# Attention features moved beside the QKV products, and an attention stage by tiles of 128 tokens

## The diff under test

The two stages before routing are written anew. The first, `feature_phase`, sweeps the blocks twice: K and V products in the first sweep, Q products in the second, one product of 128x512 in each slot. The normalised activations are stored to DRAM in the first sweep and loaded again in the second. Rotation, norm, feature product and sine of a tile follow its product some slots later, between the products of others (LAG = 6). The swapped halves come by a DMA from SBUF to SBUF. The norms of four tiles are gathered in eight partitions, where root and reciprocal are taken once, and are spread to 128 partitions through DRAM before the rotated tile is scaled. Features and V go to DRAM. The output weights are split into high and low parts at the end of this stage. The second, `attention_phase`, goes by tiles of 128 tokens: the scores of tile t, the whole output product of tile t-1, the contexts of tile t. K features are laid out by ScalarE, scores alternate between the two halves of the rows, and the output bias is added by VectorE and no longer by a product. Both stages are written out without device loops. Routing and feed-forward are not touched.

```diff
-def project_phase(nc, x, w_qkv_t, b_qk, identity, same_head, qk_scratch, v_scratch):
...
-def mix_phase(nc, x, qk_scratch, v_scratch, cos_t, sin_t, features, phase, v_bias, own_token, w_o_t, o_bias,
-              bias_signs, router, router_bias, out, score_out, scale_out):
...
+def feature_phase(nc, x, w_qkv_t, b_qk, identity, head_sums, cos_t, sin_t, features, phase, v_bias, w_o_t, h_scratch,
+                  norm_scratch, feat_scratch, v_scratch, region_a, held):
...
+    BATCH = 4
+    LAG = 6
+    MM_BANKS, STAGES, SWAPS, TURNS, RAWS = 3, 7, 3, 4, 4
...
+        def tile_of(g):
+            if not 0 <= g < ALL:
+                return None
+            if g >= SWEEP:
+                return A_TILES + g - SWEEP
+            return g // SLOTS * K_TILES + g % SLOTS if g % SLOTS < K_TILES else None
...
+            def swap_halves(n):
+                b = n % SWAPS
+                sp.wait_ge(staged, n + 1)
+                if n >= SWAPS:
+                    sp.wait_ge(rot_done, n - SWAPS + 1)
+                for at in range(0, P, ROTARY_SHIFT):
+                    other = at ^ ROTARY_SHIFT
+                    sp.dma_start(swap[b][at:at + ROTARY_SHIFT, :], stage[n % STAGES][other:other + ROTARY_SHIFT, :]).then_inc(swapped[b], 16)
+            def store_h(bk, k):
+                sp.wait_ge(lo_done, TILES * (bk + 1))
+                for j, half in enumerate((h_hi, h_lo)):
+                    sp.dma_start(h_scratch[bk, j, :, k, :], half[bk % 2][:, k, :].bitcast(F32)).then_inc(h_stored, 16)
+            def load_h(bk, k):
+                sp.wait_ge(mm_done, SWEEP + SLOTS * (bk - 1))
+                sp.wait_ge(h_stored, 32 * KT * min(blocks, blocks - 1 + bk))
+                for j, half in enumerate((h_hi, h_lo)):
+                    sp.dma_start(half[bk % 2][:, k, :].bitcast(F32), h_scratch[bk, j, :, k, :]).then_inc(h_loaded, 16)
...
+            def store_norms(q):
+                sp.wait_ge(bounded, q + 1)
+                sp.dma_start(norm_scratch[q], inverse[q % 2][0:2 * BATCH, :]).then_inc(norm_stored, 16)
+            def spread_norms(q):
+                sp.wait_ge(norm_stored, 16 * (q + 1))
+                for j in range(BATCH):
+                    if q:
+                        sp.wait_ge(scaled, BATCH * (q - 1) + j + 1)
+                    src = norm_scratch[q, 2 * j:2 * j + 2, :].unsqueeze(1).to_broadcast([2, HEAD, TOK_BLOCK])
+                    sp.dma_start(spread[j][:], src).then_inc(spread_in[j], 16)
+            def store_feature(e):
+                sp.wait_ge(sin_done, e + 1)
+                dst = feat_scratch[e // SLOTS % blocks, e // SWEEP * KV_HEADS + e % SLOTS]
+                sp.dma_start(dst, turns[e % TURNS][:]).then_inc(feat_stored[e % TURNS], 16)
...
+            def rotate(n):
+                st, sw, bb = stage[n % STAGES], swap[n % SWAPS], block_of(n)
+                dve.wait_ge(cs_in[bb % 2], 32 * (bb // 2 + 1))
+                dve.wait_ge(swapped[n % SWAPS], 64 * (n // SWAPS + 1))
+                nc.vector.tensor_tensor(st[:], st[:], cs[bb % 2][:, 0, :], ALU.mult).then_inc(cos_done, 1)
+                dve.wait_ge(sine_done, n + 1)
+                dve.wait_ge(cos_done, n + 1)
+                nc.vector.tensor_tensor(st[:], st[:], sw[:], ALU.add).then_inc(rot_done, 1)
+            def invert(q):
+                inv = inverse[q % 2][0:2 * BATCH, :]
+                dve.wait_ge(rooted, q + 1)
+                nc.vector.reciprocal(inv, inv).then_inc(inverted, 1)
+                dve.wait_ge(inverted, q + 1)
+                nc.vector.tensor_scalar(inv, inv, 1e6, None, ALU.min).then_inc(bounded, 1)
+            def scale(n):
+                dve.wait_ge(spread_in[n % BATCH], 16 * (n // BATCH + 1))
+                dve.wait_ge(rot_done, n + 1)
+                nc.vector.tensor_tensor(stage[n % STAGES][:], stage[n % STAGES][:], spread[n % BATCH][:], ALU.mult).then_inc(scaled, 1)
...
+            for g in range(ALL + LAG + 2):
+                if v_of(g - 1) is not None:
+                    add_v_bias(g - 1, v_of(g - 1))
+                if front_at(g) is not None:
+                    measure(front_at(g))
+                if tile_of(g - 2) is not None:
+                    rotate(tile_of(g - 2))
+                if front_at(g) is not None:
+                    normalise(front_at(g))
+                if 0 <= g - LAG - 1 < ALL:
+                    fraction(g - LAG - 1)
+                if batch_at(g - 1) is not None:
+                    invert(batch_at(g - 1))
+                for i in pieces_at(g):
+                    low_piece(i)
+                if front_at(g - 1) is not None:
+                    low(front_at(g - 1))
+                if 0 <= g - LAG < ALL and (g - LAG >= SWEEP or g % 2 == 0):
+                    scale(tile_of_unit(g - LAG))
...
+            def root(q):
+                act.wait_ge(norm_done, BATCH * (q + 1))
+                if q >= 2:
+                    act.wait_ge(norm_stored, 16 * (q - 1))
+                nc.scalar.activation(inverse[q % 2][0:2 * BATCH, :], norm_ps[0:2 * BATCH, :], ACT.Sqrt).then_inc(rooted, 1)
...
+            def product(g):
+                bk, s = g // SLOTS, g % SLOTS
+                par = bk % 2
+                hh, hl, bank = h_hi[par], h_lo[par], mm[g % MM_BANKS]
...
+                for k in range(KT):
+                    if v_of(g) is None:
+                        c = slice(s % TILES * P, (s % TILES + 1) * P)
+                        terms = split_passes(whi[:, k, c], wlo[:, k, c], hh[:, k, :], hl[:, k, :])
+                    else:
+                        c = slice(v_of(g) % TILES * P, (v_of(g) % TILES + 1) * P)
+                        terms = split_passes(hh[:, k, c], hl[:, k, c], whi[:, k, :], wlo[:, k, :])
+                    for t, (a, b) in enumerate(terms):
+                        last = nc.tensor.matmul(bank[:], a, b, start=(k == 0 and t == 0), stop=(k == KT - 1 and t == 2))
+                last.then_inc(mm_done, 1)
+            def norm(n):
+                j, q = n % BATCH, n // BATCH
+                pe.wait_ge(squared, n + 1)
+                if j == 0 and q:
+                    pe.wait_ge(rooted, q)
+                at = 2 * (BATCH - 1 - j)
+                nc.tensor.matmul(norm_ps[:], sums[:, at:at + P], squares[n % 2][:], start=(j == 0),
+            def unit(e):
+                n = tile_of_unit(e)
+                pe.wait_ge(scaled, n + 1)
+                if e >= 2:
+                    pe.wait_ge(turn_done, e - 1)
+                kind = 1 + e % 2 if e < SWEEP else 0
+                nc.tensor.matmul(pair_ps[e % 2][:], feat_w[:, kind, :], stage[n % STAGES][:], start=True, stop=True).then_inc(p_done, 1)
+            pe.wait_ge(consts_in, 16 * 6)
...
+            for g in range(ALL + LAG):
+                if g < ALL:
+                    product(g)
+                if tile_of(g - 1) is not None:
+                    norm(tile_of(g - 1))
+                if front_at(g) is not None:
+                    transposes(front_at(g))
+                if 0 <= g - LAG < ALL:
+                    unit(g - LAG)
+def attention_phase(nc, x, feat_scratch, v_scratch, own_token, o_bias, router, router_bias, out, score_out, scale_out,
+                    wo_hi, wo_lo):
...
+            def load_k(t):
+                if t >= 2:
+                    sp.wait_ge(k_laid, t - 1)
+                first = t % TILES * P
+                sp.dma_start(kraw[t % 2][:], feats[t // TILES, :, 0:KV_HEADS, first:first + P]).then_inc(k_in[t % 2], 16)
...
+            def add_bias(t, h):
+                cols = slice(h * 512, (h + 1) * 512)
+                dve.wait_ge(y_done, HALVES * t + h + 1)
+                if t >= 2:
+                    dve.wait_ge(scored, t - 1)
+                nc.vector.tensor_tensor(y[t % 2][:, cols], y_ps[h][:], bo[:, cols], ALU.add).then_inc(y_added, 1)
+                dve.wait_ge(y_added, HALVES * t + h + 1)
+                if t:
+                    dve.wait_ge(measured1, 3 * t)
+                nc.vector.bn_stats(stats1[:, h, :], y[t % 2][:, cols]).then_inc(measured1, 1)
+                if h == HALVES - 1:
...
+            for t in range(tiles + 2):
+                if t < tiles:
+                    for s in (SPT * t, SPT * t + 1):
+                        mask(s)
+                if 0 < t <= tiles:
+                    for h in range(HALVES):
+                        add_bias(t - 1, h)
+                if t < tiles:
+                    for s in (SPT * t, SPT * t + 1):
+                        low(s)
+                if t >= 2:
+                    route(t - 2)
...
+            def lay_out(t):
+                act.wait_ge(k_in[t % 2], 16 * (t // 2 + 1))
+                if t >= 2:
+                    act.wait_ge(att_done, SPT * (t - 1))
+                nc.scalar.activation(kf[t % 2][:], kraw[t % 2][:].rearrange("p g (n t) -> p n g t", t=GROUP), ACT.Copy).then_inc(k_laid, 1)
...
+                for g in range(4):
+                    tok = slice(first + g * GROUP, first + (g + 1) * GROUP)
```

(372 more changed lines are left out.)

988 lines of the change are left out of this document (249 added, 739 removed).

## The program it belongs to

```python
q = (h @ Wq.T + bq)   # 16 heads of 64
k = (h @ Wk.T + bk)   # 8 heads of 64
v = (h @ Wv.T + bv)
q, k = rotary(q), rotary(k); k, v = repeated to 16 heads
def _softmax_kernel(x, R):
    n = jnp.sqrt(jnp.sum(x * x, axis=-1, keepdims=True))
    x = x / jnp.maximum(n, 1e-06)
    p = jnp.einsum('...d,ed->...e', x, R)
    return jnp.concatenate([jnp.sin(p), jnp.cos(p)], axis=-1) / math.sqrt(F)
kv = jnp.einsum('bhsf,bhsd->bsfd', kp, v)
out = jnp.einsum('bhsf,bsfd->bhsd', qp, kv).reshape(b, s, HID) @ Wo.T + bo

x = x + _layernorm(attn(_layernorm(x)))
x = x + _layernorm(ffn(_layernorm(x)))   # ffn: the 2048 tokens with the largest x @ w_r
```

## The kernel as it stood

| | before |
|---|---|
| device time, median of 3 (lowest to highest) | 3350.11 us (3346.86 to 3350.5) |
| profiled execution's span | 3351.8 us |
| TensorE multiplications, busy | 3028.9 us (90%) |
| VectorE, busy | 1875.1 us (56%) |
| ScalarE, busy | 887.3 us (26%) |
| GpSimd, busy | 457.0 us (14%) |
| DMA, mean rate over the span | 78 GB/s |

### One profiled run, no edit

One profiled execution on the slowest core, in us unless ns is written; L12 is line 12 of the kernel. 1 busy time (PEld: TensorE's weight loads), 2 busy tenths in 40 slices (PEclk: granted clock), 3 DMA queues, 4 the chain that ended last, 5 costly groups with the idle time before them and its releaser, 6 DMA issues. The chain is left out here.

```text
span 3351.8 us, 40444 instructions
## 1 busy us (share of the span) xinstructions
PE 3028.9 (90%) x13758; PEld 2376.9 (71%) x13758; DVE 1875.1 (56%) x2310; ACT 887.3 (26%) x1268; POOL 457.0 (14%) x453
## 2 busy tenths in 40 slices
PE   4999999999589888988892799999998799999995
PEld 3777777777366656666572688888886688888884
DVE  5666656655677878787854444444444344444444
ACT  4222232222342333323310322221223222221211
POOL 0000000000223433334322200000002400000003
PEclk9999999999778999989995899999999899999998
DMA  4111111111544444435321411111112511111111
GB/s 146 63 57 67 66 57 66 60 63 41 138 133 107 118 110 116 119 91 135 100 57 50 164 50 50 50 44 50 44 50 88 182 44 50 50 50 48 46 44 69
DMA packets 160938, 262.64 MB, mean 78 GB/s; under 512 B 50388, under 2 KB 83798, under 8 KB 160856
## 3 DMA queue, kind: packets, MB, share of 16 engines
q1 hardware_dynamic: 151320, 227.95, 22.9%
q0 software_dynamic: 9536, 33.58, 2.8%
HBM read 202.69 MB, written 58.77 MB: 78 GB/s over the span
## 5 line engine op out<-in xcount | busy, mean ns | idle before, releaser
L1487 DVE TENSOR_TENSOR f_acc<-f_o_ps,f_acc 128x512 f32<-128x512 f32 x512 | 346.5, 689 | 245.8 <-PE f_o_ps L1709 245.8
L231 DVE RECIPROCAL squares<-squares 128x512 f32<-128x512 f32 x96 | 321.9, 3353 | 277.4 <-ACT squares L282 277.4
L1709 PE MATMUL f_o_ps<-f_w_hi,f_h_hi 128*128 128x512 f32 x1024 | 402.4, 393 | 18.5 <-DVE f_acc L1487 17.3
L1691 PE MATMUL f_h_ps<-f_xt_hi,f_w_hi 128*128 128x512 f32 x1024 | 402.1, 393 | 13.6 <-DVE f_xt_lo L1494 13.6
L1709 PE MATMUL f_o_ps<-f_w_lo,f_h_hi 128*128 128x512 f32 x1024 | 401.8, 392 | 0.0
L1709 PE MATMUL f_o_ps<-f_w_hi,f_h_lo 128*128 128x512 f32 x1024 | 401.2, 392 | 0.0
L1691 PE MATMUL f_h_ps<-f_xt_lo,f_w_hi 128*128 128x512 f32 x1024 | 400.6, 391 | 0.0
L1691 PE MATMUL f_h_ps<-f_xt_hi,f_w_lo 128*128 128x512 f32 x1024 | 400.2, 391 | 0.0
L1581 ACT ACTIVATE f_w_hi<-f_raw 128x1024 fp32r<-128x1024 f32 x128 | 134.9, 1054 | 920.0 <-DMA f_raw<-in_w 920.0
L1475 DVE TENSOR_TENSOR f_w_lo<-f_raw,f_w_hi 128x1024 fp32r<-128x1024 f32 x128 | 156.3, 1221 | 336.0 <-ACT f_w_hi L1581 336.0
L325 PE MATMUL mm<-h_hi,w_hi 128*128 128x512 f32 x768 | 316.2, 412 | 2.5 <-DVE h_lo L210 2.5
(11 more groups left out here) (186 smaller groups left out, 4754.6 us busy)
## 6 DMA issues: line engine op xcount, KB each, us to landing
f_raw<-in_w SPq DMA_DIRECT2D x128, 512.0 KB, 3.6
qk_scratch<-stage SPq DMA_DIRECT2D x96, 256.0 KB, 2.0
qk_in<-qk_scratch SPq DMA_DIRECT2D x96, 256.0 KB, 2.8
qk_swap<-qk_scratch SPq DMA_DIRECT2D x384, 64.0 KB, 2.5
xt<-in_x SPq DMA_DIRECT2D x32, 512.0 KB, 3.8
xr<-in_x SPq DMA_DIRECT2D x32, 512.0 KB, 4.8
out_x<-xr SPq DMA_DIRECT2D x32, 512.0 KB, 3.8
v_scratch<-stage SPq DMA_DIRECT2D x32, 256.0 KB, 2.1
```

The source lines that it names most:

```text
L231: nc.vector.reciprocal(sq[:], sq[:]).then_inc(recip_done, 1)
L1487: nc.vector.tensor_tensor(acc[at], o_ps[j % O_BANKS][:], acc[at], ALU.add).then_inc(added, 1)
L1691: last = nc.tensor.matmul(h_ps[b][f][:], a, w, start=(k == 0 and t == 0), stop=(k == KT - 1 and t == 2))
L1709: last = nc.tensor.matmul(o_ps[j % O_BANKS][:], a, b, start=(f == 0 and t == 0), stop=(f == FT - 1 and t == 2))
```

## Timing with the edit

The kernel now needs 5.2% more time.

The changed kernel takes 3524.97 us in the median of four executions (3513.41 to 3525.55), beside 3349.31 us for the kernel before, also of four: 1.0518 of it, 95% interval 1.0502 to 1.0535, or 176 us slower.

The account below looks back on a forecast made before the run. TensorE was taken to bound both stages: first stage to 973 us (920 us work, 15 us stalls), 45 us to 1018 us, attention 520 us to 1538 us, against 1764 us, 226 us less. Forecast 3125 us, between 3070 and 3215.

Parts of the forecast that it names:

- I add 15 us for stalls: In the new first stage: stalls add 15 us to TensorE's 920 us of work from about 38 us, ending about 973 us.
- 1018 us were forecast: Start of attention: first stage ends at 973 us, then last norm chain, stage boundary and first loads cost some 45 us.
- The rival that was named: First stage: stored and reloaded activations crowd DMAs, late swaps and norms hold each product 2 us; near 3400 us; slower 0.06.
- A slot of the first stage: First stage, TensorE: a product takes 5.48 us, a norm product and a feature product about 0.9 us each.
- Attention was put at 520 us for 32 tiles: Attention stage: scores, contexts and 48 output multiplications take 16.5 us a tile, about 520 us for 32, ending at 1538 us.
- The gain that was looked for: Both rewritten stages: they end at 1538 us where 1764 us stood, 226 us less; routing and feed-forward stay.
- 973 us were forecast: End of the new first stage: start at about 38 us, 920 us of TensorE work, 15 us of stalls.

## Review

### Why the prediction was wrong

- **What decided.** The changed kernel is 176 us slower since its norms are spread by a DMA whose source pattern has 2 rows outermost. While only spreads are under way, the DMA share (the mean busy share of the core's 16 DMA engines) is 0.13, that is two engines, at 51 GB/s, so the four spreads of a batch take about 20.5 us, 24 times. With the same bytes sent by head, in two DMAs of 64 partitions, such a DMA lands in 3.1 us in the median and the kernel takes 3170.13 us, 0.947 of the time before: 355 us back by this alone. With half of the spreads sent by head it takes 3320.29 us. The Trainium skill, page "DMA: Bandwidth & Descriptors", section "Why a DMA increments its semaphore by 16 and not by 1", has the rule: the number of engines is the largest up to 16 that divides the slowest dimension larger than 1 of both patterns. By that rule the source's 2 allows two engines and the 64 of a head sixteen. The trace agrees on the two, with 0.13; by head, eight DMAs were issued within 5.58 us and each landed in 3.1 us in the median, where two engines take 20.5 us for the same bytes.
- **The step that failed: "I add 15 us for stalls".** The forecast put 15 us of stalls into the first stage; it priced the new DMAs by their volume and gave the spread no price of its own. TensorE stood for 392 us there (325.9 us before feature products and 50.8 + 13.0 + 2.5 us before others, the sum of its waits), and attention began at 1431 us where 1018 us were forecast: these 413 us are more than the 400 us by which the time was missed. With the spreads by head the same waits sum to 105 us. The stage's last feature product then ends at 1065 us and not at 1418 us: the stage is 353 us longer with the slow spreads. Of these, 287 us are the difference in waits. The other 66 us are the same 3776 multiplications taking longer, 1025.8 us of busy time against 959.3 us, at a mean granted clock of 0.88 against 0.97; after a stall of 12.62 us the clock stood at its lower level, 0.50.
- **More than the spread was late.** Of VectorE's waits for DMAs in the first stage, the larger part was not before the scaling that reads the spread (122.2 us) but before the rotation that reads the swapped halves (284.2 us) and before V buffers that wait for their stores (93.0 us). With the spreads by head the three fall to 34.2, 146.8 and 0 us. One queue issues all these DMAs: behind the spreads a store needed 4.97 us to issue, where another took 0.33 us, and a swap took 11 us from its first issue, where the median to landing is 2.5 us. A share of each DMA may also wait behind the spreads on the two occupied engines; the profile does not name engines, and no run separates this from the held queue.
- **The rival that was named had the right victims and the wrong cause.** The forecast let the kernel become slower if the stored and reloaded activations crowded the DMA engines and made swaps and norms late. Swaps and norms were late, but without that traffic the kernel still took 3510.09 us. The reload costs about 27 us when the spreads are quick (3170.13 against 3143.1 us) and at most some 15 us beside the slow ones (3524.97 against 3510.09 us, where executions of the changed kernel differ by up to 12 us); each kernel without it was timed once.
- **What held.** A slot of the first stage was worked out at 5.48 us for the product and 0.9 us each for norm and feature product, 7.3 us; an undisturbed one takes 7.21 us. Attention was put at 520 us for 32 tiles; it ran from 1431 to 1941 us, 510 us, at 15.0 us a tile in steady state with some 25 us of waits, nearly all of them before its third tile. The gain that was looked for is there as soon as the spreads go by head: 178 us against the forecast 224 us (3349.31 less 3125). What is missing of it lies in the first stage: its products end at 1028 us where 973 us were forecast, and up to there TensorE still waits 52.5 us before feature products; VectorE waits 146.8 us for swaps and 34.2 us for spreads in that stage.

### What to carry to other kernels

Price a DMA by the number of engines that its access pattern can use, and not by its bytes alone: look at the outermost dimension of source and destination, and put a large one there (64 here, where 2 stood), even if that makes two DMAs of one. A low DMA share beside long DMA waits (0.13 is two of sixteen) is the sign; the tile named in the wait need not be the one to blame, as what stands before it in the queue may be. When a chain through DRAM is put between products of a TensorE-bound stage, add the lowered clock after each stall to the price of the stall (66 us beside 287 us here).

### What the runs showed of the hardware

- Scores that alternate between the two row halves ran at a higher rate: 32 instructions, those of two supers, took 2.06 us, where in the kernel before 16, all of one half and then all of the other, took 1.71 us. That is most of the 1.5 us by which an attention tile was shorter than forecast.
